# Narrower lookups, three evictions on another engine and an earlier scatter in an attention and experts kernel

## The edit

In the choice, ranks, one-hot picks, products and the looked-up key numbers are bf16 with the eight candidates as the outer axis; both lookups are made together, one operation per half, and the sum over the eight is taken by three halving additions. The scale is taken from each head's first value only, and without the step that keeps the exponent alone. ScalarE empties the banks of the two table transposes, and writes the high parts of `pmT` and of `zhl`; VectorE subtracts to get the low parts as before. The pieces of the second tile's choice are spread otherwise over the groups: three of them now stand before the first maxima. `empty_pm` moves one group later. In the second stage TensorE scatters piece n + 1 before the up products that follow piece n, and VectorE takes the low part of piece 7 ahead of the product of piece 8.

```diff
-            iota8 = sb("iota8", [P, TOP], F32)
+            iota8 = sb("iota8", [P, TOP, NC], BF16)
...
-            topf = sb("topf", [P, HS, TOP], F32)
+            topf = sb("topf", [P, 2, TOP, EH, 2], BF16)
             cand = sb("cand", [P, EH, TOP, TOP], F32)
             best = sb("best", [P, NC], F32)
             besti = sb("besti", [P, NC], U32)
-            rank = sb("rank", [P, 2, NC], U32)
-            pick = sb("pick", [P, NC, TOP], F32)
-            prod = sb("prod", [P, NC, TOP], F32)
-            big = sb("big", [P, 5], F32)
+            ranki = sb("ranki", [P, 2, NC], U32)
+            rank = sb("rank", [P, 2, NC], BF16)
+            pick = sb("pick", [P, 2, TOP, NC], BF16)
+            prod = sb("prod", [P, 2, TOP, NC], BF16)
+            big = sb("big", [P, 3], F32)
...
-                    + [("tab0", "D"), ("pm0", "D"), ("sc0", "A"), ("sc1", "A"), ("pm1", "D"), ("sc2", "A"),
-                       ("sc3", "A"), ("tab1", "D"), ("pm2", "D"), ("oT0", "D"), ("oT1", "D"), ("zT0", "D"), ("zT1", "D"),
+                    + [("tab0", "A"), ("pm0", "D"), ("sc0", "A"), ("sc1", "A"), ("pm1", "D"), ("sc2", "A"),
+                       ("sc3", "A"), ("tab1", "A"), ("pm2", "D"), ("oT0", "D"), ("oT1", "D"), ("zT0", "D"), ("zT1", "D"),
...
+                    def empty_tab(w):
+                        if not first:
+                            act.wait_ge(st_tab[w], 16 * i)
+                        act.wait_ge(aux_full, NU * i + UI[f"tab{w}"] + 1)
+                        src = bank(f"tab{w}")[:, 0:3 * P].rearrange("p (a g e q) -> p a g e q", a=3, e=2, q=8)
+                        act.activation(tabT[0:64, w].rearrange("p a (g q) -> p a g q", q=8), src[0:64, :, :, 0], ACT.Copy)
+                        act.activation(tabT[64:128, w].rearrange("p a (g q) -> p a g q", q=8), src[64:128, :, :, 1],
+                                       ACT.Copy).then_inc(aux_act, 1)
+
...
+                    def pm_high(half):
+                        act.wait_ge(aux_full, NU * i + UI[f"pm{half}"] + 1)
+                        act.activation(pmT_h[:, half % 2], bank(f"pm{half}")[:, 0:P], ACT.Copy).then_inc(pm_hi, 1)
+
+                    def z_high():
+                        act.wait_ge(st_z, 16 * i + 16)
+                        for w in range(W):
+                            act.wait_ge(aux_full, NU * i + UI[f"zT{w}"] + 1)
+                            act.activation(zhl[:, 0, :, w * P:(w + 1) * P],
+                                           bank(f"zT{w}")[:, 0:KD * P].rearrange("p (k t) -> p k t", k=KD), ACT.Copy,
+                                           scale=2.0 ** Z_BITS).then_inc(z_hi, 1)
+
                     for n in range(NG):
                         if n != 1:
                             exps(n)
+                        if n == 7:
+                            z_high()
+                        if n % 2 == 0 and n > 0:
+                            pm_high(n // 2 - 1)
                         if n == 0:
                             empty_v(2)
                             exps(1)
                         elif 2 <= n < 6:
+                            if n == 2:
+                                empty_tab(0)
                             empty_sc(n - 2)
                         elif n == 6:
+                            empty_tab(1)
                             for m in range(2):
                                 act.wait_ge(aux_full, NU * i + UI[f"oT{m}"] + 1)
                                 act.activation(oT_half(m), bank(f"oT{m}")[:].rearrange("p (c t) -> p c t", c=4),
@@ -539,6 +571,7 @@
                         act.activation(probT[n % 2][:], ptb[:], ACT.Copy).then_inc(pt_ev, 1)
                         if n == 0:
                             empty_v(3)
+                    pm_high(3)
 
...
-                        dve.tensor_copy(topf[:], topi[:]).then_inc(t_topf, 1)
+                        for s in range(2):
+                            ids_s = topi[:].rearrange("p (h s) k -> p s k h", s=2)[:, s]
+                            last = dve.tensor_copy(topf[:, s], ids_s.unsqueeze(3).broadcast_to([P, TOP, EH, 2]))
+                        last.then_inc(t_topf, 1)
                         for h in range(EH):
                             last = dve.max(best[:, h * TOP:(h + 1) * TOP], cand[:, h].rearrange("p a b -> p (a b)"))
                         last.then_inc(t_best, 1)
@@ -688,19 +725,14 @@
                     def scale():
 
                         dve.wait_ge(t_best, t + 1)
-                        dve.tensor_reduce(out=big[:, 0:1], in_=best[:], axis=AX.X, op=ALU.max).then_inc(t_scale, 1)
-                        dve.wait_ge(t_scale, 4 * t + 1)
-                        dve.tensor_scalar(out=big[:, 1:2], in0=big[:, 0:1], scalar1=2.0 ** -100, scalar2=None,
-                                          op0=ALU.max).then_inc(t_scale, 1)
-                        dve.wait_ge(t_scale, 4 * t + 2)
-                        dve.tensor_scalar(out=big[:, 2:3].bitcast(U32), in0=big[:, 1:2].bitcast(U32),
-                                          scalar1=0x7F800000, scalar2=None, op0=ALU.bitwise_and).then_inc(t_scale, 1)
-                        dve.wait_ge(t_scale, 4 * t + 3)
-                        dve.tensor_scalar(out=big[:, 3:4], in0=big[:, 2:3], scalar1=2.0 ** -14, scalar2=None,
-                                          op0=ALU.mult).then_inc(t_scale, 1)
-                        dve.wait_ge(t_scale, 4 * t + 4)
-                        dve.tensor_copy(unscale[:, bass.ds(t, 1)], big[:, 3:4])
-                        dve.reciprocal(big[:, 4:5], big[:, 3:4]).then_inc(t_inv, 1)
+                        dve.tensor_reduce(out=big[:, 0:1], in_=best[:].rearrange("p (h k) -> p h k", k=TOP)[:, :, 0],
+                                          axis=AX.X, op=ALU.max).then_inc(t_scale, 1)
+                        dve.wait_ge(t_scale, t + 1)
+                        dve.tensor_scalar(out=big[:, 1:2], in0=big[:, 0:1], scalar1=2.0 ** -100,
+                                          scalar2=2.0 ** -15, op0=ALU.max, op1=ALU.mult).then_inc(t_unscale, 1)
+                        dve.wait_ge(t_unscale, t + 1)
+                        dve.tensor_copy(unscale[:, bass.ds(t, 1)], big[:, 1:2])
+                        dve.reciprocal(big[:, 2:3], big[:, 1:2]).then_inc(t_inv, 1)
 
...
-                        dve.tensor_scalar(out=rank[:, 0], in0=besti[:], scalar1=3, scalar2=None,
+                        dve.tensor_scalar(out=ranki[:, 0], in0=besti[:], scalar1=3, scalar2=None,
                                           op0=ALU.logical_shift_right)
-                        dve.tensor_scalar(out=rank[:, 1], in0=besti[:], scalar1=7, scalar2=None,
-                                          op0=ALU.bitwise_and).then_inc(t_rank, 1)
-
-                    def lookup(s):
-
-                        if s == 1:
-                            dve.wait_ge(t_key, 2 * t + 1)
-                        if s == 0:
-                            dve.wait_ge(t_rank, t + 1)
-                            dve.wait_ge(t_topf, t + 1)
-                        dve.tensor_tensor(out=pick[:], in0=rank[:, s].unsqueeze(2).broadcast_to([P, NC, TOP]),
-                                          in1=iota8[:].unsqueeze(1).broadcast_to([P, NC, TOP]),
-                                          op=ALU.is_equal).then_inc(t_pick, 1)
-                        dve.wait_ge(t_pick, 2 * t + s + 1)
-                        f = topf[:].rearrange("p (h s) k -> p h s k", s=2)[:, :, s, :]
-                        dve.tensor_tensor(
-                            out=prod[:].rearrange("p (h c) a -> p h c a", c=TOP),
-                            in0=pick[:].rearrange("p (h c) a -> p h c a", c=TOP),
-                            in1=f.unsqueeze(2).broadcast_to([P, EH, TOP, TOP]), op=ALU.mult).then_inc(t_prod, 1)
-                        dve.wait_ge(t_prod, 2 * t + s + 1)
-                        dve.tensor_reduce(out=keyi[:, s], in_=prod[:], axis=AX.X, op=ALU.add).then_inc(t_key, 1)
+                        dve.tensor_scalar(out=ranki[:, 1], in0=besti[:], scalar1=7, scalar2=None,
+                                          op0=ALU.bitwise_and).then_inc(t_low, 1)
+                        dve.wait_ge(t_low, t + 1)
+                        dve.tensor_copy(rank[:], ranki[:]).then_inc(t_rank, 1)
+
+                    def lookup():
+
+                        dve.wait_ge(t_rank, t + 1)
+                        for s in range(2):
+                            last = dve.tensor_tensor(out=pick[:, s], in0=rank[:, s].unsqueeze(1).broadcast_to([P, TOP, NC]),
+                                                     in1=iota8[:], op=ALU.is_equal)
+                        last.then_inc(t_pick, 1)
+
+                    def found():
+
+                        dve.wait_ge(t_topf, t + 1)
+                        dve.wait_ge(t_pick, t + 1)
+                        for s in range(2):
+                            last = dve.tensor_tensor(
+                                out=prod[:, s].rearrange("p a (h c d) -> p (a h) c d", h=EH, d=2),
```

(87 more changed lines are left out.)

## The program it belongs to

```python
x = L0_attn_x                                # (2, 2048, 256) f32
xn = _layernorm(x, axis=-1)
x = x + attn(xn) + ffn(xn)

# attn: 16 heads of 64, segments of 128 tokens, 16 stored keys and values per head
h = rmsnorm(xn, gamma); q, k, v = split(h @ w_qkv)
sim = einsum('bwhid,bwhjd->bwhij', q, cat(pm_k, k)) * scale, causal within the segment
out = softmax(sim) @ cat(pm_v, v); return out @ w_out

# ffn: 8 heads, 64 x 64 = 4096 experts, 8 chosen per head
xn = _rmsnorm(xn, norm_w); q = (xn @ w_q.T).reshape(b, t, H, 2, DK)
s1, i1 = top_k(sim1, 8); s2, i2 = top_k(sim2, 8)      # 64 keys in each half
all_idx = i1[..., :, None] * 64 + i2[..., None, :]
all_sc = s1[..., :, None] + s2[..., None, :]
fs, pk = top_k(all_sc, 8); fi = take_along_axis(all_idx, pk)
hidden = gelu(einsum('btd,bthkd->bthk', xn, expert_down[fi])) * relu(fs)
return einsum('bthk,bthkd->btd', hidden, expert_up[fi])
```

## The kernel as it stood

| | before |
|---|---|
| median of three runs | 1810.9 us |
| profiled execution, its own time | 1810.6 us |
| its span in the trace | 1808.9 us |
| granted TensorE clock, mean | 0.98 |
| busy in the span: TensorE / VectorE / ScalarE / GpSimd | 93% / 86% / 46% / 7% |
| 60 to 500 us (first stage): TensorE / VectorE / ScalarE busy | 428.33 / 389.27 / 240.32 of 440 us |
| 440 to 494.3 us (first stage): TensorE / VectorE / ScalarE busy | 52.66 / 49.35 / 29.46 of 54.3 us |
| 900 to 990 us (between the stages): TensorE / VectorE busy | 49.24 / 64.00 of 90 us |
| 1400 to 1800 us (second stage): TensorE / VectorE / ScalarE busy | 386.73 / 342.75 / 161.72 of 400 us |

### Its profile

How to read it: one execution, slowest core, us unless ns; L and a number is a source line. 1 busy time by engine, 2 the same in 40 slices (tenths; PEclk the granted TensorE clock), 3 DMA queues, 4 the chain that set the end, 5 groups by cost and what they waited for, 6 DMA issues and landing times. The chain is left out here.

```text
span 1808.9 us, 45872 instructions
## 1 busy us (share of the span) xinstructions
PE 1679.0 (93%) x16962; PEld 1409.2 (78%) x16962; DVE 1547.3 (86%) x4710; ACT 838.1 (46%) x2030; POOL 128.0 (7%) x240
## 2 busy tenths in 40 slices
PE   6999999999999999999945799999999999999999
PEld 5677777777777777777734688889888888888888
DVE  5589999999999989999985888888889888888896
ACT  2655545555545555545525334444443334444442
POOL 1000001100001100001119000000000000000000
PEclk9999999999999999999968799999999999999999
DMA  5011110001110001110400000000000000000000
GB/s 190 12 33 40 39 37 30 19 31 39 39 37 30 19 31 39 39 37 31 199 27 11 7 24 18 22 6 22 22 22 22 22 22 16 17 11 22 22 22 12
DMA packets 47253, 60.41 MB, mean 33 GB/s; under 512 B 5744, under 2 KB 38512, under 8 KB 46704
## 3 DMA queue, kind: packets, MB, share of 16 engines
q1 hardware_dynamic: 47216, 59.92, 10.1%
HBM read 43.98 MB, written 15.93 MB: 33 GB/s over the span
## 5 line engine op out<-in xcount | busy, mean ns | idle before, releaser
L297 PE MATMUL ups<-upw_h,tok_l 128*128 128x256 f16 x1024 | 280.3, 274 | 29.8 <-DVE tok_l L1488 29.8
L1356 ACT ACTIVATE tok_h<-early 128x512 f16<-128x512 f32 x256 | 161.3, 630 | 315.6 <-DVE early L1480 315.6
L298 PE MATMUL ups<-upw_l,tok_h 128*128 128x256 f16 x1024 | 280.1, 273 | 0.0
L299 PE MATMUL ups<-upw_h,tok_h 128*128 128x256 f16 x1024 | 280.0, 273 | 0.0
L298 PE MATMUL dps<-zb,wd_h 128*128 128x256 f16 x1024 | 279.1, 273 | 0.0
L299 PE MATMUL dps<-zb,wd_h 128*128 128x256 f16 x1024 | 279.1, 273 | 0.0
L297 PE MATMUL dps<-zb,wd_l 128*128 128x256 f16 x1024 | 279.1, 273 | 0.0
L1480 DVE SCALAR_TENSOR_TENSOR early<-cps,g_s,early 128x512 f32<-128x512 f32 x256 | 190.8, 746 | 92.2 <-ACT early L1345 49.1
L1345 ACT ACTIVATE early<-dps,undo_d 128x512 f32<-128x512 f32 x256 | 175.8, 687 | 179.9 <-PE dps L299 178.5
L519 ACT ACTIVATE prob<-sim,negmax 128x144 f32<-128x144 f32 x512 | 187.6, 383 | 101.2 <-DVE negmax L804 101.2
L1488 DVE TENSOR_TENSOR tok_l<-early,tok_h 128x512 f16<-128x512 f32 x256 | 174.3, 681 | 1.6
(11 more groups left out here) (214 smaller groups left out, 3799.7 us busy)
## 6 DMA issues: line engine op xcount, KB each, us to landing
xin<-in_L_attn_x SPq DMA_DIRECT2D x17, 256.0 KB, 3.4
z_scratch<-zhl SPq DMA_DIRECT2D x16, 256.0 KB, 2.0
share<-in_L_ffn_expert_down SPq DMA_DIRECT2D x16, 256.0 KB, 2.5
share<-in_L_ffn_expert_up SPq DMA_DIRECT2D x16, 256.0 KB, 2.8
xres<-in_L_attn_x SPq DMA_DIRECT2D x16, 256.0 KB, 2.7
out<-y SPq DMA_DIRECT2D x32, 128.0 KB, 1.7
early<-in_L_ffn_expert_down SPq DMA_DIRECT2D x1, 4096.0 KB, 13.1
rows<-in_L_ffn_expert_up SPq DMA_DIRECT2D x1, 4096.0 KB, 22.7
```

Source lines behind the costliest of these rows:

```text
L297: pe.matmul(outp, wl, xh, start=first, stop=False)
L298: pe.matmul(outp, wh, xl, start=False, stop=False)
L299: return pe.matmul(outp, wh, xh, start=False, stop=last)
L1356: act.activation(tok_piece(tok_h, n), tok_piece(g, n), ACT.Copy).then_inc(tok_hi, 1)
```

## Measured

New time over old: 0.9953, so close to no change.

The kernel after takes 1802.19 us (median of five runs, 1801.51 to 1802.4) beside 1810.51 us before: ratio 0.9953, 95% interval 0.9939 to 0.9968. It is faster by 8.3 us; 1784 us was forecast.

The account below looks back on a forecast made before the run. TensorE was taken to bound both stages, VectorE nearly as full in the first. From 1810.9 us: -24 (second stage's wait), +2 (first stage), -5 (between stages) gave 1784 us, range 1768 to 1799 us.

Parts of the forecast that it names:

- scattering one piece ahead gives VectorE each piece about 1.3 us earlier: Second stage: TensorE scatters ahead of twelve up products; with the low part ahead, this was to exceed TensorE's 1.7 us wait.
- the low part ahead: Second stage: the low half of piece 7 goes out before the product of piece 8, worth 0.65 us.
- the whole wait: Second stage: TensorE's wait for the first tile's low half was to go, 1.66 us x 15 = 25, say 24 us.
- The first stage: forecast +2 us: First stage: relieving VectorE buys back TensorE's stalls, but new waits for the tables stand against it; net +2 us.
- The relief of VectorE: First stage: bf16 passes, and table copies and high parts moved to ScalarE, take some 7 us a turn off VectorE.
- 1.35 and 0.3 us: First stage: new costs per turn, 1.35 us for score matmuls awaiting the first table's bank, some 0.3 us for the second table.
- the old stalls: First stage: TensorE's stalls for late exponentials and a late normalisation, 0.67 and 0.68 us in the turn shown, to be bought back.
- Between the stages: forecast -5 us: Between stages: shorter lookups and scale save about 3 us for the last tile's choice, 1 to 2 us for the one before.
- The strongest way to a slower kernel: First stage: ScalarE's copies cost over 3 us a turn, 48 us, no stalls come back; about 1830 us; chance of slower 0.07.

## Afterwards

### Why the forecast fell short

The time was forecast at 1784 us with a range of 1768 to 1799 us; it is 1802.19 us. The direction was right, and the size of the gain was a third of what was forecast.

In a turn of the second stage the choice weights come in sixteen scatter pieces from TensorE. VectorE multiplies each by the Gelu values (the product), ScalarE writes the result's high part and VectorE its low part, and TensorE's up products of the first tile wait for the low part of the eighth piece, piece 7.

**The cause of the measured gain.** It is one reordering in the second stage: VectorE takes the low part of piece 7 ahead of the product of piece 8. With that alone on the kernel before, the time was 1802.94 us (ratio 0.9961, 0.9947 to 0.9975), as good within the noise as the whole change (0.9953, 0.9939 to 0.9968). TensorE's wait for the eighth low part fell from 1.66 to 1.18 us in each turn, and the turn from 51.22 to 50.74 us; over sixteen turns that is 7.7 us of the 8.4 us by which the second stage became shorter. What the rest of the change did before the second stage cancelled out: that stage began at 938.87 us before and 938.76 after.

**The step that failed: "scattering one piece ahead gives VectorE each piece about 1.3 us earlier", and so the wait goes, 24 us.** The pieces do come earlier: TensorE made pieces 0 and 1 in one go of 1.10 us, where the second had begun 1.77 us behind the first. But VectorE wasn't waiting for them: in the kernel before piece 7 had been ready for 1.25 us when VectorE took it. VectorE works without a gap from the first product of a turn (1253.98 us) to the low part of piece 7 (1269.21), held by its own work, 5 us of it the building of one-hot operands for the last four pieces, put between the products. The waits of about 0.4 us for scatter pieces that a turn shows all come after piece 8, where TensorE's wait no longer depends on them. The scatter ahead alone, on the kernel before, gave 1810.18 us, ratio 1.0003 (0.9993 to 1.0012). What the wait hangs on was shown by moving 1.13 us of VectorE's building of operands behind the product of piece 8, on the kernel after: the turn fell by 1.12 us, the wait was gone and the time was 1784.57 us. The other half of the term, the low part ahead, was sized at 0.65 us, the time of a product, and brought 0.48, since the two low parts now stand one behind the other and took 1.47 us where 1.28 us is usual: the second starts when ScalarE's high part of piece 7 is done, at 1265.45 us, some 0.2 us after VectorE would have been free for it. What the whole wait is worth was sized well: 24 us were forecast, and the run without the wait is 25.5 us faster than the kernel before. The two means named did not remove it.

**The first stage: forecast +2 us, and measured +2.9 us at the last turn's end (907.85 to 910.75 us at an addition that ends it on VectorE; 0.10 us a turn, the rest in the first and the last); the mechanism was right, and the closeness of the sum partly luck.** Two sums cancel. The relief of VectorE (its busy time fell from 49.3 to 43.1 us a turn, 6.2 us where 7 had been forecast) took away nearly all of TensorE's 1.6 us of stalls a turn, for exponentials and a normalisation that came late. But the tables' banks, now emptied by ScalarE behind the exponentials of a whole group, made TensorE wait 0.94 us before the first score products and 0.75 us before the transposes of the outputs; 1.35 and 0.3 us had been forecast, and only their sum was nearly met. With the first table alone put back on VectorE the turn fell from 54.30 to 53.28 us and the time to 1785.1 us (ratio to before 0.9864, 0.9848 to 0.9881). So the relief of VectorE had a gain in it (a turn of 53.10 us, beside 54.20 before, when both tables were back on VectorE and the second in a better place), which was given back by the placing of the table copies, two of 0.33 us for each table. Taking the copies themselves off VectorE is no part of that gain: with both tables back on it, the old stalls stayed away (0.2 us at most). Which of the rest did it, the narrower lookups, the high parts moved to ScalarE or the new order of the pieces of choice, is not shown; no run takes them apart.

**What the second table hangs on was not foreseen, in the forecast or in a later expectation.** With both tables back on VectorE, the second right after the maxima of group 6, the turn took 54.73 us and the kernel 1813.8 us, where 1776 us had been expected: VectorE stood 1.81 us before a copy whose data wasn't there, with 2 us of other work behind it, and the low part that frees the other bank for the outputs came 2.07 us late. That made the turn 0.43 us longer, 7 us in all. Another 5.4 us came from four stretches of the first stage, each 0.4 to 1.8 us after the end of such a wait, in which the granted clock was 0.50 (1.2 GHz) for 3.2 to 3.4 us. With the same copy put behind that work the wait was 0.5 us, the clock was 1.00 in all turns, and the time was 1782.0 us. That VectorE can't pass over an instruction that waits is also what the Trainium skill says ("PSUM — Partial Sum Buffer", section "Engine vs sequencer instructions": its queue is strictly first in, first out); the trace agrees, with 1.81 us idle ahead of work that needed nothing.

**Between the stages: forecast -5 us, measured -3.0 us from the addition that ends the first stage's last turn to the start of the second stage (31.02 us before, 28.01 after); the size was off.** Choosing the last tile's experts takes 15.55 us on VectorE before and 13.95 us after, 1.6 us less where about 3 had been forecast; the tile before it saves as much, within the 1 to 2 us forecast. The six f32 passes of 0.69 us (4.3 us start to start) had been taken for bf16 passes of some 0.35 us each, which is 2.1 us; the four bf16 passes, three halving additions and a cast that took their place make 3.0 us.

The strongest way to a slower kernel, over 3 us a turn lost to ScalarE's copies, did not come: they cost 1.7 us a turn, and the time of the old stalls was won back.

### What to carry to other kernels

Before counting on an operand that comes earlier, look whether its reader stands idle at that very place: an idle time taken from another part of the same turn tells nothing of the run of work that ends the wait, and an engine that is busy without a gap up to there gains only by work moved behind it. When banks go round in a fixed order between engines, an eviction belongs to the engine that gets to it first in its own order, not to the one with most idle time: ScalarE had been busy for only 240 of 440 us of this stage before, but it had 1.4 us of exponentials ahead of the copy, and TensorE waited 0.94 us. And a copy on an in-order engine has its place where its data has just come, behind the work that doesn't need it.

### What the runs showed of the hardware

A bf16 two-tensor pass over 512 elements took 422 ns, over 256 elements 292 ns, and one over 128 elements with an f32 output also 292 ns: the last halving of the size took no time off, so that three halving additions (419, 292 and 292 ns) cost 1.0 us beside 1.37 us for the two f32 reductions of 686 ns that they replace. A 64x192 copy out of PSUM took ScalarE 0.33 us and VectorE 0.35 to 0.36 us, so which engine had it made no difference to its length, only to when it could start.

Between 65 and 890 us, well inside the first stage, TensorE's granted clock was 1.00 in every kernel but one: that in which TensorE waited 2.07 us once a turn. There it was 0.50 (1.2 GHz) in four stretches of 3.2 to 3.4 us; each began 0.4 to 1.8 us after such a wait had ended, and the clock came back to 1.00 while TensorE went on working. The wait stood in fifteen turns, so it did not bring the lower clock each time, and what decides it is not shown. The other kernels, whose longest wait in a turn of this stage was 0.5 to 0.94 us, show none.
